# Attention row sums: accumulators folded to 16 rows by adding transfers instead of products with ones

## The chip, the core and the metric

The kernel runs on one core of a Trainium2 chip. The core has TensorE (matrix products, in the profile PE, with PEld for its weight loads), VectorE (DVE), ScalarE (ACT), GpSimd (POOL) and SyncE (SP), each with its own instruction stream, and 16 DMA engines. The engines meet only through semaphores. The metric is the device time of one execution in microseconds. The kernel before takes 3034.02 us, the median of 3 runs (3029.51 to 3037.72).

## The reference

Input is `x`, 4 images of 56 x 56 pixels and 256 channels. Layer 0 is group norm, self-attention over the 3136 pixels with 8 heads of 32, a projection, and a residual; layer 1 is group norm and a row-wise sigmoid attention with a residual. The change is in layer 0's attention:

```python
qkv = jnp.einsum('bhwc,cd->bhwd', x, w_qkv)
qkv = qkv.reshape(b, h * w, 3, nh, hd).transpose(2, 0, 3, 1, 4)
q, k, v = (qkv[0], qkv[1], qkv[2])
attn = jnp.einsum('bnqd,bnkd->bnqk', q * scale, k * scale)
attn = jax.nn.softmax(attn, axis=-1)
out = jnp.einsum('bnqk,bnkd->bnqd', attn, v)
```

Softmax needs, for every query and head, the sum of the exponentials over all 3136 keys. The kernel takes the exponentials with a fixed shift and divides at the end.

## The kernel before

Three stages follow one another: group norm with the q, k and v products (`part_a`), attention (`part_b`), and the projection with layer 1 (`last_stage`). The change is in `part_b`.

A **unit** is 448 queries of one group of 4 heads of one image: 7 x 2 x 4 = 56 units, numbered u. Keys lie on the partitions, in tiles of 128: a unit has 24 full tiles (kt 0 to 23) and half a tile. An even unit u and the odd unit after it share one tile for their two halves, so a pair has 49 **steps** (PAIR = 49): kt 0 to 24 in the even unit, where 24 is the shared tail, and kt 0 to 23 in the odd one. In each step

- TensorE makes the scores of 4 heads in `scores` (L1325, the tail L1335), and two steps later (LAG = 2) adds the weighted values into `out_ps` (L1343);
- ScalarE takes the exponentials, head 0 first (448 columns) and then heads 1 to 3 (1344 columns), into one of 8 buffers `prob` (RING = 8), the tail into `prob_tail` (L1583). In step kt = 1 it also copies the output of the unit before (L1408);
- VectorE adds the tile of 128 x 1792 exponentials into one of two accumulators, `total` (one of 3, by u) and `other` (one of 2), L1398 for the first two adds and L1402 for the rest: 21 adds a unit. Tile 23 (BY_DMA) and the tail are added by transfers.

What is left is a sum over the 128 partitions. At the boundary of two units GpSimd issues, in this order: the transfer that adds tile 23 into `other` (L1727, it waits for VectorE's add of tile 21), the one that adds the 64 rows of the tail into `total` (L1733), then, for the unit before that, `fetch_sums` (L1744 and L1746, to DRAM and back, to have the 1792 sums as 128 x 14), the merge of `other` into `total` (L1740), and `spread_inverse` (L1751, and four loads L1756 that spread each head's inverse over 32 partitions). Each of them waits on GpSimd for what it needs, and what stands behind waits with it.

Two units later, in step kt = 2 (SUMS_AT), TensorE multiplies the merged `total` with ones (L1372), into a bank of `scores`, and ScalarE copies the result to `sums` (L1413) between its two exponentials of that step. In step 3 TensorE's scores wait for the copy. VectorE takes the reciprocal after its add of tile 9 (INVERT_AT, L1660) and multiplies the output after tile 17 (SCALE_AT, L1418). Tile 7 of a unit is written to the `prob` buffer that L1727 reads. The last two units take their sums apart from this, unit 54 in step 13 of unit 55 (LATE_SUMS), unit 55 after the loop.

SyncE loads queries for each unit, keys and values for each group of 7 units, in 5 pieces, and stores the outputs.

## Time and profile before

| what | value |
|---|---|
| median of 3 runs | 3034.02 us |
| the profiled execution | 3037.13 us, its span 3035.4 us |
| TensorE busy | 2959.2 us (97%) |
| VectorE busy | 2677.9 us (88%) |
| ScalarE busy | 2678.3 us (88%) |
| GpSimd busy | 485.9 us (16%) |
| DMA bytes | 353.03 MB, mean 116 GB/s |
| chain that ended last, by engine | PE 49%, ACT 31%, issue 14%, DVE 3% |

Busy shares are over the whole span, of which attention is the stretch from about 340 to 2750 us. In the chain "issue" is time in which nothing that the profile shows was waited for. Matrix products are pipelined and their ends are modelled, so TensorE's 97% doesn't say that it is full. TensorE's granted clock is at its full level throughout attention. A row in time of an engine gives start, length, line, output and inputs, a count, and in brackets the idle time before it with what ended it.

### The profile page before, as it was taken

The page shows a single profiled execution, that of the slowest core. Times are in us where ns is not written, and L with a number is a line of the kernel's source. Part 1 is how long each engine was busy: PE and PEld are TensorE (multiplying, and loading weights), DVE is VectorE, ACT ScalarE, POOL GpSimd, SP SyncE. Part 2 cuts the span into 40 slices and gives each one's busy share as a digit, 9 for nine tenths or more (in the row PEclk, how much of TensorE's full clock was granted, in tenths as well). Part 3 has the DMA queues.
Part 4 walks back from the last instruction along what each step waited for, and adds up shares of the span by engine and source line. Part 5 has one row for each costly group of instructions (what it writes and reads, how often), then busy time and mean ns, then how long its engine had stood idle before and what let it go on. Part 6 is the DMA issues. An engine that isn't in the chain of part 4 may idle for free.

```text
span 3035.4 us, 76764 instructions
## 1 busy us (share of the span) xinstructions
PE 2959.2 (97%) x32412; PEld 1396.2 (46%) x32412; DVE 2677.9 (88%) x1958; ACT 2678.3 (88%) x3389; POOL 485.9 (16%) x637
## 2 busy tenths in 40 slices
PE   7998999999999999999999999999999999997999
PEld 6887333333333333333333333333333333335887
DVE  5664899999999999999999999999999999996654
ACT  5555999999999999999999999999999999993444
POOL 2222011111111111111111111111111111114220
PEclk9999999999999999999999999999999999998999
DMA  8789443364336433643364336333633445344432
GB/s 306 299 315 356 109 80 71 67 149 81 72 69 149 80 73 69 149 79 72 70 149 81 73 68 149 72 79 71 146 75 72 73 87 132 70 70 152 152 92 74
DMA packets 155086, 353.03 MB, mean 116 GB/s; under 512 B 22888, under 2 KB 120128, under 8 KB 153728
## 3 DMA queue, kind: packets, MB, share of 16 engines
q0 software_dynamic: 32336, 139.74, 26.5%
q1 hardware_dynamic: 122416, 208.51, 19.9%
q8 instruction: 250, 4.10, 0.5%
q14 instruction: 84, 0.69, 0.1%
HBM read 118.22 MB, written 103.80 MB: 73 GB/s over the span
## 4 chain that ended last, share of the span: by engine, by line
PE 49%; ACT 31%; issue 14%; DVE 3%; POOL 1%; DMA 1%; ACTq 0%; SPq 0%; POOLq 0%; DVEq 0%
ACT b_prob L1583 29%; PE b_out L1343 19%; PE b_scores L1325 16%; PE c_bank L267 2%; PE c_bank L268 2%; PE c_bank L269 2%; PE b_scores L1372 2%; PE b_scores L1335 1%; ACT b_prob_tail L1583 1%; DVE b_total L1402 1%; PE a_bank L267 1%; POOL a_xn_low L552 1%; PE a_bank L269 1%; PE a_bank L268 1%; PE c_bank L915 1%
## 5 line engine op out<-in xcount | busy, mean ns | idle before, releaser
L1583 ACT ACTIVATE b_prob<-b_scores 128x448 f32<-128x448 f32 (+1 forms) x2688 | 2291.9, 918 | 31.2 <-PE b_scores L1325 18.2
L1343 PE MATMUL b_out<-b_prob,b_v_st 128*32 128x448 f32 x10752 | 1289.0, 551 | 0.2 <-ACT b_prob L1583 0.2
L1325 PE MATMUL b_scores<-b_q_st,b_k_st 32*128 32x448 f32 x16128 | 1188.1, 395 | 12.5 <-ACT b_prob L1583 7.4
L1325 PEld LDWEIGHTS b_scores<-b_q_st,b_k_st 32*128 32x128 f32 x16128 | 667.8, 183 | 1012.5 <-ACT b_prob L1583 892.2
L1402 DVE TENSOR_TENSOR b_total<-b_total,b_prob 128x1792 f32<-128x1792 f32 x560 | 1128.1, 2014 | 0.0
L1402 DVE TENSOR_TENSOR b_other<-b_other,b_prob 128x1792 f32<-128x1792 f32 x505 | 1019.2, 2018 | 6.8 <-ACT b_prob L1583 1.0
L1343 PEld LDWEIGHTS b_out<-b_prob,b_v_st 128*32 128x32 f32 x10752 | 218.2, 108 | 421.7 <-issue 415.8
L1727 POOL DMA_DIRECT2D b_other<-b_prob x55 | 49.5, 900 | 1059.4 <-ACT b_prob L1583 1059.4
L1398 DVE TENSOR_TENSOR b_other<-b_prob 128x1792 f32<-128x1792 f32 x56 | 113.4, 2026 | 95.8 <-ACT b_prob L1583 95.8
L971 ACT ACTIVATE c_fg<-c_bank,c_bias_fg 32x448 f32<-32x448 f32 x56 | 35.1, 626 | 119.5 <-PE c_bank L269 118.8
L1756 POOL DMA_DIRECT2D b_inv<-inv_scratch x216 | 108.3, 507 | 139.9 <-DMA inv_scratch<-b_inv_few 139.9
L612 DVE SCALAR_TENSOR_TENSOR a_parts<-a_bank,a_parts 128x448 fp32r<-128x448 f32 x112 | 69.8, 623 | 63.1 <-ACT a_parts L508 63.1
L1398 DVE TENSOR_TENSOR b_total<-b_prob 128x1792 f32<-128x1792 f32 x56 | 113.2, 2021 | 13.6 <-ACT b_prob L1583 12.9
L1746 POOL DMA_DIRECT2D b_inv_few<-sums_scratch x54 | 31.0, 575 | 468.6 <-DMA sums_scratch<-b_sums 457.1
L267 PE MATMUL a_bank<-a_xn_high,a_w_high 128*128 128x448 f32 x224 | 86.5, 386 | 10.1 <-POOL a_xn_low L552 9.8
L1017 POOL TENSOR_TENSOR c_att_low<-c_att,c_att_high 128x896 fp32r<-128x896 f32 x28 | 64.8, 2323 | 151.1 <-ACT c_att_high L960 151.1
L1073 DVE TENSOR_TENSOR c_yn_low<-c_yn,c_yn_high 128x896 fp32r<-128x896 f32 x28 | 30.6, 1093 | 64.8 <-ACT c_yn_high L965 64.8
L508 ACT ACTIVATE a_parts<-a_bank 128x448 fp32r<-128x448 f32 x112 | 61.1, 545 | 28.9 <-PE a_bank L269 22.3
L268 PE MATMUL a_bank<-a_xn_low,a_w_high 128*128 128x448 f32 x224 | 82.9, 370 | 0.0
L269 PE MATMUL a_bank<-a_xn_high,a_w_low 128*128 128x448 f32 x224 | 82.9, 370 | 0.0
L1751 POOL DMA_DIRECT2D inv_scratch<-b_inv_few x54 | 30.6, 566 | 314.2 <-DVE b_inv_few L1660 306.2
L552 POOL TENSOR_TENSOR a_xn_low<-a_xn,a_xn_high 128x896 fp32r<-128x896 f32 x28 | 59.4, 2123 | 77.2 <-ACT a_xn_high L489 77.2
(151 smaller groups left out, 2246.2 us busy)
## 6 DMA issues: line engine op xcount, KB each, us to landing
b_other<-b_prob POOLq DMA_DIRECT2D x55, 896.0 KB, 6.6
b_total<-b_other POOLq DMA_DIRECT2D x55, 896.0 KB, 6.5
q_scratch<-a_parts SPq DMA_DIRECT2D x56, 448.0 KB, 7.5
k_scratch<-a_parts SPq DMA_DIRECT2D x56, 448.0 KB, 7.3
b_q_st<-q_scratch SPq DMA_DIRECT2D x56, 448.0 KB, 3.4
b_total<-b_prob_tail POOLq DMA_DIRECT2D x55, 448.0 KB, 9.4
a_x_in<-in_x SPq DMA_DIRECT2D x28, 448.0 KB, 8.1
xT_scratch<-a_xT SPq DMA_DIRECT2D x4, 3136.0 KB, 10.3
```

What stands on the lines that cost most here:

```text
L267: nc.tensor.matmul(out, lh, rh, start=first, stop=False)
L268: nc.tensor.matmul(out, lh, rl, start=False, stop=False)
L269: return nc.tensor.matmul(out, ll, rh, start=False, stop=last)
L552: nc.gpsimd.tensor_tensor(xn_low[:, :, s], xn[:, c % XR], xn_high[:, :, s].bitcast(F32), ALU.subtract) \
L612: v.scalar_tensor_tensor(out=parts[:, n, 1, :], in0=bank_q[i % 3][:, 0:CW], scalar=SCALE, in1=parts[:, n, 0, :].bitcast(F32), op0=ALU.mult ...
L1017: nc.gpsimd.tensor_tensor(att_low[n % SPLITS][:], att[:, n % AR], att_high[n % SPLITS][:].bitcast(F32), ALU.subtract).then_inc(att_split, 1)
L1325: last = nc.tensor.matmul(scores[:, bank_of(side, h), 0:CW], k_st[g][ks][rows, cols], q_st[rows, slot, qs, :], start=n == 0, stop=n == len ...
L1343: last = nc.tensor.matmul(out_ps[h * HD:(h + 1) * HD, 0:CW], v_st[g][:, of, h * HD:(h + 1) * HD], probs[:, h, :], start=first, stop=done)
L1398: nc.vector.tensor_tensor(out, prob[:, ring(kt - 1)], prob[:, ring(kt)], ALU.add).then_inc(added, 1)
L1402: nc.vector.tensor_tensor(out, out, prob[:, ring(kt)], ALU.add).then_inc(added, 1)
L1583: nc.scalar.activation(into[:, to, :], scores[:, of, 0:CW], ACT.Exp, bias=-SHIFT).then_inc(exps, 1)
L1756: pool.dma_start(inv[h * HD:(h + 1) * HD, :], d["inv"][u, h:h + 1].broadcast_to([HD, CW])) \
```

## The change

For units 0 to 53 the products with ones and ScalarE's copy are gone. After the merge GpSimd issues three transfers that add rows of `total` to others (`fold_rows`): rows 64 to 127 to rows 0 to 63, 32 to 63 to 0 to 31, and 16 to 31 to 0 to 15. The 16 rows left are stored to DRAM (`store_sums`). At the next boundary they come back into the space of `sums` as 64 partitions of 16 x 28 numbers (`load_sums`), VectorE adds the 16 and takes the reciprocal, now of 64 x 28. The first fold is issued ahead of `spread_inverse`, the other two and the store after it. VectorE's first add of a unit now waits for the store of the sums three units before, where it waited for their products. The last two units are as before.

```diff
-    SUMS_AT, INVERT_AT, SCALE_AT = 2, 9, 17
+    INVERT_AT, SCALE_AT = 9, 17
+    FOLDS = 3
...
+    few_rows = sums[0:SPREAD].rearrange("p (r n) -> p r n", r=FOLDED)
+    inv_few = second("inv_few", [SPREAD, HG * CW // SPREAD])
...
-                        v = unit_at(u, kt - 1, SUMS_AT, LATE_SUMS)
-                        if v is not None:
-                            pe.wait_ge(sum_copied, START + v + 1)
+                        if sums_by_products(u, kt - 1):
+                            pe.wait_ge(sum_copied, START + LAST[0] + 1)
                         score(n)
-                        v = unit_at(u, kt, SUMS_AT, LATE_SUMS)
-                        if v is not None:
+                        if sums_by_products(u, kt):
                             pe.wait_ge(exps, START + 2 * (NK + n))
-                            merged_sums(pe, v, (n + 1) % 2)
+                            merged_sums(pe, LAST[0], (n + 1) % 2)
...
-                    v = unit_at(u, kt, SUMS_AT, LATE_SUMS)
-                    if v is not None:
-                        if v:
-                            act.wait_ge(sums_stored, 16 * v)
-                        copy_sums(act, nc.scalar.copy, v, (n + 1) % 2)
+                    if sums_by_products(u, kt):
+                        act.wait_ge(reduced, START + LAST[0])
+                        copy_sums(act, nc.scalar.copy, LAST[0], (n + 1) % 2)
...
-                            dve.wait_ge(summed, START + 1 + u - 2)
+                            dve.wait_ge(sums_stored, 16 * (u - 2))
...
                             dve.wait_ge(sums_loaded, 16 * (v + 1))
+                            if v:
+                                dve.wait_ge(inv_stored, 16 * v)
+                            nc.vector.tensor_reduce(inv_few[:], few_rows.rearrange("p r n -> p n r"), AX.X, ALU.add) \
+                                .then_inc(reduced, 1)
+                            dve.wait_ge(reduced, START + v + 1)
                             nc.vector.reciprocal(inv_few[:], inv_few[:]).then_inc(inverted, 1)
...
+                def fold_rows(u, step):
+                    rows = P >> (step + 1)
+                    if step:
+                        pool.wait_ge(folded, 16 * (FOLDS * u + step))
+                    else:
+                        pool.wait_ge(merged, 16 * (u + 1))
+                    pool.dma_start(total[0:rows, u % 3], total[rows:2 * rows, u % 3], accum_op=ALU.add).then_inc(folded, 16)
+
+                def store_sums(u):
+                    pool.wait_ge(folded, 16 * FOLDS * (u + 1))
+                    pool.dma_start(d["sums"][u], total[0:FOLDED, u % 3].rearrange("p h t -> p (h t)")).then_inc(sums_stored, 16)
+
+                def load_sums(u):
                     pool.wait_ge(sums_stored, 16 * (u + 1))
+                    pool.wait_ge(reduced, START + u)
+                    pool.dma_start(few_rows, d["sums"][u].rearrange("r (p n) -> p r n", p=SPREAD)).then_inc(sums_loaded, 16)
...
                 for u in range(1, UNITS):
                     merge_last_tiles(u - 1)
                     if u > 1:
-                        fetch_sums(u - 2)
+                        load_sums(u - 2)
                     merge_accumulators(u - 1)
+                    if u - 1 < LAST[0]:
+                        fold_rows(u - 1, 0)
                     if u > 1:
                         spread_inverse(u - 2)
+                    if u - 1 < LAST[0]:
+                        for step in range(1, FOLDS):
+                            fold_rows(u - 1, step)
+                        store_sums(u - 1)
```

GpSimd's queue at one boundary, before (`b_` marks the tiles of attention):

```order
L1727 DMA b_other<-b_prob 128x1792 [waits b_added,b_exps]
L1733 DMA b_total<-b_prob_tail 64x1792 [waits b_added]
L1744 DMA sums_scratch<-b_sums 4x448 [waits b_sum_copied]
L1746 DMA b_inv_few<-sums_scratch 128x14 [waits b_sums_stored]
L1740 DMA b_total<-b_other 128x1792 [waits b_merged,b_last_merged,b_tile_merged]
L1751 DMA inv_scratch<-b_inv_few 128x14 [waits b_inverted]
L1756 DMA b_inv<-inv_scratch 32x448 [waits b_scaled,b_inv_stored]
L1756 DMA b_inv<-inv_scratch 32x448 x3
```

and the same boundary after the change, up to the first transfer of the next one:

```order
L1738 DMA b_other<-b_prob 128x1792 [waits b_added,b_exps]
L1744 DMA b_total<-b_prob_tail 64x1792 [waits b_added]
L1768 DMA b_sums<-sums_scratch 64x16x28 [waits b_reduced,b_sums_stored]
L1751 DMA b_total<-b_other 128x1792 [waits b_merged,b_last_merged,b_tile_merged]
L1759 DMA b_total<-b_total 64x1792 [waits b_merged]
L1772 DMA inv_scratch<-b_inv_few 64x28 [waits b_inverted]
L1777 DMA b_inv<-inv_scratch 32x448 [waits b_scaled,b_inv_stored]
L1777 DMA b_inv<-inv_scratch 32x448 x3
L1759 DMA b_total<-b_total 32x1792 [waits b_folded]
L1759 DMA b_total<-b_total 16x1792 [waits b_folded]
L1763 DMA sums_scratch<-b_total 16x1792 [waits b_folded]
L1738 DMA b_other<-b_prob 128x1792 [waits b_added,b_exps]
```

The store and load of one unit's sums no longer follow each other; the load no longer waits for ScalarE; three folds and a store have come in, the first of them ahead of the inverse's store.

VectorE around its work on the sums, after the add of tile 9, before:

```order
L1402 TENSOR_TENSOR b_total<-b_total,b_prob 128x1792 [waits b_added,b_exps]
L1402 TENSOR_TENSOR b_other<-b_other,b_prob 128x1792 [waits b_added,b_exps]
L1660 RECIPROCAL b_inv_few<-b_inv_few 128x14 [waits b_sums_loaded]
L1402 TENSOR_TENSOR b_total<-b_total,b_prob 128x1792 [waits b_added,b_exps]
L1402 TENSOR_TENSOR b_other<-b_other,b_prob 128x1792 [waits b_added,b_exps]
```

and after:

```order
L1411 TENSOR_TENSOR b_total<-b_total,b_prob 128x1792 [waits b_added,b_exps]
L1411 TENSOR_TENSOR b_other<-b_other,b_prob 128x1792 [waits b_added,b_exps]
L1668 TENSOR_REDUCE b_inv_few<-b_sums 64x28 [waits b_inv_stored,b_sums_loaded]
L1671 RECIPROCAL b_inv_few<-b_inv_few 64x28 [waits b_reduced]
L1411 TENSOR_TENSOR b_total<-b_total,b_prob 128x1792 [waits b_added,b_exps]
```

The reduction stands ahead of the reciprocal, and takes the wait for the loaded sums.

ScalarE in steps 1 to 3 of a unit, before:

```order
L1408 COPY b_att<-b_out 128x448 [waits b_pv_done,b_att_stored0]
L1583 ACTIVATE b_prob<-b_scores 128x448 [waits b_added,b_pv_done,b_scored]
L1413 COPY b_sums<-b_scores 128x448 [waits b_summed,b_sums_stored]
L1583 ACTIVATE b_prob<-b_scores 128x1344
L1583 ACTIVATE b_prob<-b_scores 128x448 [waits b_added,b_pv_done,b_scored]
```

and after:

```order
L1590 ACTIVATE b_prob<-b_scores 128x1344
L1417 COPY b_att<-b_out 128x448 [waits b_pv_done,b_att_stored0]
L1590 ACTIVATE b_prob<-b_scores 128x448 [waits b_added,b_pv_done,b_scored]
L1590 ACTIVATE b_prob<-b_scores 128x1344
L1590 ACTIVATE b_prob<-b_scores 128x448 [waits b_added,b_pv_done,b_scored]
```

The copy of the sums between the two exponentials is gone.

## Rows read from the trace of the kernel before

**Rows 1.** The page: chain that ended last, shares of the span by line.

```profile
ACT b_prob L1583 29%; PE b_out L1343 19%; PE b_scores L1325 16%; PE c_bank L267 2%; PE c_bank L268 2%; PE c_bank L269 2%; PE b_scores L1372 2%; PE b_scores L1335 1%; ACT b_prob_tail L1583 1%; DVE b_total L1402 1%; PE a_bank L267 1%; POOL a_xn_low L552 1%; PE a_bank L269 1%; PE a_bank L268 1%; PE c_bank L915 1%
```

**Rows 2.** VectorE in time: start, us, engine, line, names, count, [idle before <-releaser].

```profile
703.96 2.03 DVE L1398 TENSOR_TENSOR b_other<-b_prob 128x1792 f32<-128x1792 f32 x1 [3.08 <-ACT b_prob L1583]
745.89 2.03 DVE L1398 TENSOR_TENSOR b_other<-b_prob 128x1792 f32<-128x1792 f32 x1 [0.38 <-ACT b_prob L1583]
790.65 2.03 DVE L1398 TENSOR_TENSOR b_other<-b_prob 128x1792 f32<-128x1792 f32 x1 [3.08 <-ACT b_prob L1583]
```

**Rows 3.** ScalarE in time, an even unit's first row, then an odd unit's three.

```profile
742.87 9.63 ACT L1583 ACTIVATE b_prob<-b_scores 128x1344 f32<-128x1344 f32 x11
...
1480.20 0.58 ACT L1583 ACTIVATE b_prob<-b_scores 128x448 f32<-128x448 f32 x1
...
1481.47 1.30 ACT L1583 ACTIVATE b_prob<-b_scores 128x1344 f32<-128x1344 f32 x1
1483.28 11.94 ACT L1583 ACTIVATE b_prob<-b_scores 128x448 f32<-128x448 f32 x14 [0.52 <-PE b_scores L1325]
```

**Rows 4.** TensorE in time, tiles 2 and 3 of the same odd unit.

```profile
1478.95 0.88 PE L1325 MATMUL b_scores<-b_q_st,b_k_st 32*128 32x448 f32 x12
...
1480.73 0.94 PE L1343 MATMUL b_out<-b_prob_tail,b_v_st 128*32 128x448 f32 x8
...
1482.35 0.88 PE L1325 MATMUL b_scores<-b_q_st,b_k_st 32*128 32x448 f32 x12
```

**Rows 5.** Groups by shape (count, busy us, mean ns), then VectorE in time in one unit.

```profile
L601 DVE TENSOR_REDUCE a_chunk_max<-a_bank 128x1 f32<-128x448 f32 x28 | 17.2, 615 | 3.2 <-PE a_bank L395 3.2
L1073 DVE TENSOR_TENSOR c_yn_low<-c_yn,c_yn_high 128x896 fp32r<-128x896 f32 x28 | 30.6, 1093 | 64.8 <-ACT c_yn_high L965 64.8
...
1572.50 2.03 DVE L1398 TENSOR_TENSOR b_other<-b_prob 128x1792 f32<-128x1792 f32 x1 [1.56 <-ACT b_prob L1583]
...
1586.25 0.23 DVE L1660 RECIPROCAL b_inv_few<-b_inv_few 128x14 f32<-128x14 f32 x1
...
1601.82 0.62 DVE L1418 TENSOR_TENSOR b_att<-b_att,b_inv 128x448 f32<-128x448 f32 x1
```

**Rows 6.** GpSimd in time over one boundary.

```profile
742.21 0.91 POOL L1727 DMA_DIRECT2D b_other<-b_prob  x1 [19.97 <-ACT b_prob L1583]
743.87 0.83 POOL L1733 DMA_DIRECT2D b_total<-b_prob_tail  x1 [0.76 <-DVE b_total L1402]
...
763.17 2.01 POOL L1756 DMA_DIRECT2D b_inv<-inv_scratch  x4 [2.44 <-DMA inv_scratch<-b_inv_few]
```

**Rows 7.** Transfers issued at that boundary: count, KB, median us from issue to landing.

```profile
b_other<-b_prob POOLq DMA_DIRECT2D x1, 896.0 KB, 6.5
b_total<-b_prob_tail POOLq DMA_DIRECT2D x1, 448.0 KB, 9.4
...
b_total<-b_other POOLq DMA_DIRECT2D x1, 896.0 KB, 6.9
```

**Rows 8.** Queues (packets, MB, share): 709.3 to 710.9 us, its load, whole span.

```profile
q0 software_dynamic: 32, 0.01, 5.7%
...
b_inv_few<-sums_scratch POOLq DMA_DIRECT2D x1, 7.0 KB, 1.9
...
q1 hardware_dynamic: 122416, 208.51, 19.9%
```

**Rows 9.** Single microseconds with a 128-row merge, a 64-row merge; last: clock, share, GB/s.

```profile
702.00:703.00 1.00, 1.00 (x16) 0.26 (x12) 0.00 (x0) 0.87 (x2) 0.00 (x0) 1.00 1.22 229
...
704.00:705.00 1.00, 1.00 (x16) 0.39 (x12) 1.00 (x1) 1.00 (x2) 0.00 (x0) 1.00 1.17 115
```

**Rows 10.** Transfers issued from 1520 to 1540 us, while keys and values load.

```profile
b_total<-b_other POOLq DMA_DIRECT2D x1, 896.0 KB, 11.3
...
b_total<-b_prob_tail POOLq DMA_DIRECT2D x1, 448.0 KB, 12.1
```

**Rows 11.** ScalarE in time, tile 7 of a unit during such a load.

```profile
2141.57 3.34 ACT L1583 ACTIVATE b_prob<-b_scores 128x448 f32<-128x448 f32 x4 [2.36 <-DMA b_other<-b_prob]
```

## What I expected, on record before the changed kernel ran

> **What bounds the kernel now.** I read the page first, then the chain of waits, then the order in time of each engine over two units, then the transfers. The chain goes through ScalarE's exponentials (29%) and the products around them (19% and 16%) [rows 1]. In attention, from about 340 to 2750 us of the span of 3035.4, ScalarE has hardly a gap: a step is one exponential of 448 columns and one of 1344, 1.70 us together (14 exponentials, 7 steps, in the 11.94 us from 1483.28 in [rows 3]). A pair of units lasts 86.69 us (703.96 to 790.65 in [rows 2]); its 49 steps are 83.3 and two output copies 0.8. The rest is what this change touches, and gaps ahead of the shared tail, which stay.
>
> In each unit, inside tile 2, ScalarE waits for the sum products and copies them: its first exponential began at 1480.20, its second at 1481.47, 1.27 later, where one after the other takes 0.42 (the step of 1.70 less the second's 1.29). That is 0.85 us. In an odd unit it then waits another 0.52 for the scores of tile 3 [rows 3], since TensorE has the sum products and two sets of weighted values between two score tiles [rows 4].
>
> VectorE is nearly as full. It waits only ahead of its add of tile 3: 3.08 us in the odd unit, 0.38 in the even one [rows 2]. Its own work is 86.69 - 3.46 = 83.23 us a pair. GpSimd only issues transfers, in order, and mostly waits for them.
>
> **What goes.** Units 2 to 55 lose the products and the copy. Even unit: 0.85. Odd unit: in [rows 4] the tail's values would begin at 1479.76 (0.81 after the scores at 1478.95, as in any step) instead of 1480.73. What follows on TensorE comes 0.97 sooner, and tile 3's scores reach ScalarE at 1482.31 instead of 1483.28. ScalarE is free at 1480.20 + 1.70 = 1481.9, so it still waits 0.4 and gains 0.97. A pair gains 1.82 and becomes 84.87. With 27 even and 27 odd units: 27 x 1.82 = 49.1 us, if nothing takes the place. The last two units keep their products.
>
> **VectorE.** A reduction of 64x448 numbers to 64x28 comes in each unit, and the reciprocal has 28 columns instead of 14 and waits for it. A reduction of 448 columns took 615 ns [rows 5]; I take 0.61. The reciprocal took 0.23 us with 14 columns [rows 5]; with 28 it costs between nothing and 0.23 more, I take 0.09, since most of so short an instruction is not its columns. With 0.06 for the wait between them the unit's extra is 0.76 us. Lower bound 0.6 (the reduction alone), upper 1.25 (1093 ns, a pass over 896 columns in [rows 5], and the rest as above). VectorE's pair becomes 83.23 + 1.52 = 84.75, ScalarE's is 84.87: ScalarE stays the bound by 0.12 us. At 0.82 a unit they are even, at 1.25 VectorE sets 85.73.
>
> The pair isn't level. From odd to even unit ScalarE will need 41.93 - 0.85 = 41.08 us, VectorE 41.55 + 0.76 = 42.31: it enters the even unit 1.23 late, and makes this good in the longer even one.
>
> **The transfer that ScalarE waits for.** Tile 7 takes the buffer that the boundary's first transfer reads (`b_other<-b_prob`), and this one waits for VectorE's add of tile 21. In the even unit it was issued at 742.21 and took 6.5 us [rows 6, 7], so it landed at 748.7. ScalarE begins tile 3 at 742.87 + 1.29 and tile 7 four steps later, at 751.0: spare 2.3. Of this 0.85 goes with the copy and 0.76 with VectorE, 0.7 stays. In the odd unit the same reckoning has 5.0 - 0.97 - 0.76 - 1.23 = 2.0. So there is no wait in an ordinary unit.
>
> **The fold on GpSimd's queue.** S is the issue of the boundary's first transfer (742.21). What stands behind what is in the order shown above.
> - Tail rows land at 743.87 + 9.4 = S+11.1 [rows 6, 7]. The load of the sums goes through behind them; the merge is issued at S+11.1, where it had to wait for the sums' store until S+12.3 before.
> - The load has 1024 runs of 112 B. No row has that. The load of 7 KB in 56 B runs is 32 packets, 5.7% of 16 engines over 1.6 us, 46 ns each, four runs a packet [rows 8]. At four runs a packet 1024 runs take 0.7 us an engine; at the mean of SP's queue, 79 ns (19.9% of 16 x 3035.4 us over 122416 packets) [rows 8], for each single run, 5.1 us. I take 1.5, nearer the small runs. It lands at S+13.6. The reduction is due at S+17.0 (745.89 + 13.7 as from 1572.50 to 1586.25 in [rows 5], less the 0.38 that vanishes). Covered; at 5.1 it is 0.3 late.
> - The merge lands at 11.1 + 1.5 + 6.9 [rows 7] = S+19.5.
> - Folds of 64, 32 and 16 rows follow one another. The nearest row: the 128-row merge moves 229 GB/s, the 64-row one 115 [rows 9], so half the rows take the same 4 us. Lower bound, bytes at 229 GB/s: 2.0, 1.0 and 0.5 us, each with the 2.5 that such a transfer takes beside its 4.0. Upper bound: 6.5 each. In that row source and target are the same 64 partitions; in the first fold they are different halves. I take 4.5 each.
> - First fold landed S+24.0. The store of the inverse stands behind it, landed about S+24.8. The four loads of `b_inv` are issued by S+26.8 (2.0 us in [rows 6]) and landed by S+28.9. VectorE wants them at S+33.4 (29.3 after tile 3's add [rows 5], plus 0.76 less 0.38): spare 4.5. At all upper bounds they are 1.1 late.
> - Second and third fold S+31.3 and S+35.8, store issued S+36.5. The next boundary comes at S+41.1 or, after the other unit, S+43.8: spare 4.6 at least. At all upper bounds the store is issued at S+46.1, after both.
>
> The Trainium skill (SBUF — State Buffer, section "Door 1: The DMA port swizzle") says that a transfer's bandwidth goes by the ports that its partitions reach, and that partitions 0 to 31 reach as many as 0 to 63. The halved rate in [rows 9] agrees. By that rule the second fold would take half of the first's time to move; by the upper bound above just as long. The chain would end near my value and not near S+46.1.
>
> The Trainium skill (DMA: Bandwidth & Descriptors, section "Specifications") asks for 512 B or more for line rate. It speaks against the new load of 112 B runs. The 56 B runs in [rows 8] landed in 1.9 us all the same, but there were only 128. What it would do here is the rival of late sums.
>
> **Where the cover is thin.** While keys and values of the next group come in, transfers are slow: after 1523 (an even unit) the tail rows took 12.1 us and the merge 11.3 [rows 10], and ScalarE waited at tile 7 in all three such even units, at most 2.36 us [rows 11]. There are 3 even and 3 odd such units. In an even one the tail lands at S+13.8, the merge near 13.8 + 2 + 11.3 = S+27, the first fold at 32, the last `b_inv` at 37, over 3 us late, and VectorE has no slack left for it. I charge 3 us for each even one and 1 for each odd one, where the spare is larger: 12 us.
>
> **Sum.** 3037.1 (the profiled execution, 1.7 over its span) - 49.1 + 12 = 3000.0. That execution is 3.1 over the median of the runs, so 2997 us. Ahead of the loop and from the last units' products on nothing changes.
>
> **Rivals.**
> - *VectorE becomes the bound* (late sums or a dear reduction). For: a margin of 0.12 us a pair. Against: the row of a reduction of just this length. At 1.25 us a unit 27 x 0.86 = 23 us: 3020; with the load at its upper bound another 0.3 a unit, 16: 3036.
> - *GpSimd's queue becomes the bound, slower than before.* With folds of 6.5 each and a load of 3 the store is issued at S+44.0; the next boundary's first transfer waits behind it, and ScalarE's tile 7 behind that. A pair takes 88.0, 27 x 3.1 = 84 us over 2997: 3081. It decides from a chain of 42.5 us. For: the one row with half the partitions. Against: my own chain has 4.6 us to spare.
> - *Full gain*: the slow units cost nothing more, 2985.
> - *Not what it says*: the waits on the sums stay. Against it stands the order, where TensorE and ScalarE lose these rows.
>
> **How the numbers follow.** Forecast 0.57, own range 2989 to 3011; VectorE 0.19; GpSimd's queue 0.15; full gain 0.09. The range 2984 to 3045 leaves out the queue's case and little else. About 0.3%, 9 us, is what a measurement of this kernel can tell from none. Faster, under 3025: forecast, full gain and half of VectorE's, 0.75. Within 9 us of 3034: 0.09. Slower: 0.16.
>
> **What would show it.** Right: pairs near 85 us; ScalarE's two exponentials of tile 2 close together, and 0.4 of waiting for tile 3's scores in odd units; VectorE's wait ahead of tile 3's add gone in the even unit, small in the odd; reduction near 0.6; folds landing in 4 to 5; GpSimd waiting some 5 us for VectorE at the boundary. Wrong: in ordinary units VectorE waiting for `b_sums` or `b_inv`, ScalarE waiting at tile 7, or GpSimd going from the sums' store straight to the next boundary's transfer.

## The result, and the profile after

The changed kernel took 3053.5 us (median of 4 runs, 3052.3 to 3056.4). The kernel before, run beside it, took 3033.3 (4 runs, 3029.5 to 3037.7). The ratio is 1.0067, with a 95% interval of 1.0050 to 1.0085. The forecast was 2997 us, and the range ended at 3045. The kernel became slower by 20 us where a gain of 37 was forecast: the sign was wrong, and the time lies outside the range. The profiled execution has a span of 3050.2 us at a granted clock of 0.99, against 3035.4 before.

The page of the changed kernel: busy time, the queue of the software transfers, and the chain by line, which answers to [rows 1].

```profile
PE 2926.3 (96%) x31980; PEld 1386.8 (45%) x31980; DVE 2732.7 (90%) x2012; ACT 2653.3 (87%) x3335; POOL 629.2 (21%) x799
...
q0 software_dynamic: 41840, 194.71, 39.3%
...
ACT b_prob L1590 24%; PE b_out L1350 15%; PE b_scores L1332 13%; DMA b_other<-b_prob 3%; DVE b_other L1411 3%; DVE b_total L1411 3%; PE c_bank L271 2%; PE c_bank L272 2%; PE c_bank L273 2%; PE a_bank L271 1%; PE b_scores L1342 1%; ACT b_prob_tail L1590 1%; POOL a_xn_low L556 1%; PE a_bank L273 1%; PE a_bank L272 1%
```

ScalarE's exponentials have fallen from 29% to 24% of the chain. A transfer, `b_other<-b_prob`, now stands in it with 3%, and so do VectorE's adds. The waits by engine name two things that were not there or were small before. Columns are: who waited for whom, us in total, times, the longest.

```profile
ACT b_prob L1590 <- PE b_scores L1332: 48.7, 65, 1.4
...
PE b_out L1350 <- ACT b_att L1417: 35.9, 55, 0.8
...
ACT b_prob L1590 <- DMA b_other<-b_prob: 27.0, 15, 5.4
```

The last row is ScalarE at tile 7. In the kernel before it was 3.7 us in two units, the largest part of it the 2.36 of [rows 11]; with a wait of 0.88 at tile 7 that the profile puts down to TensorE (shown below) it was 4.6. The second row is new: in 55 units TensorE waits 0.65 us for ScalarE's copy of the outputs. The first was 18.2 us in 33 times before.

Where the time went, by pairs of units (from one shared tail to the next on ScalarE, 27 intervals in each trace). A quiet pair took 86.60 to 86.70 us before and takes 86.12 now. So the change gives 0.5 us a pair and not 1.82, some 13 us in all. Four pairs in which keys of the next group are loaded took 92.12, 90.47, 93.08 and 94.06 us; three of them took 87.90, 87.39 and 90.39 before. Over 86.15 the four are 25.1 us, and over 86.65 the three were 5.7: 19.4 more. The smaller waits at tile 7, all but 2.80, 4.59, 5.30 and 5.40, are 8.9 us. The sum is -13.5 + 19.4 + 8.9 = +14.8. The stretch from the first tail to the last grew from 2344.9 to 2358.9 us, by 14.0.

The new wait in time. TensorE, then ScalarE, over steps 1 to 3 of an odd unit; the names are as in [rows 4] and [rows 3].

```profile
783.10 0.88 PE L1332 MATMUL b_scores<-b_q_st,b_k_st 32*128 32x448 f32 x12
784.62 0.96 PE L1350 MATMUL b_out<-b_prob_tail,b_v_st 128*32 128x448 f32 x8 [0.65 <-ACT b_att L1417]
785.37 0.96 PE L1350 MATMUL b_out<-b_prob,b_v_st 128*32 128x448 f32 x8
786.26 0.88 PE L1332 MATMUL b_scores<-b_q_st,b_k_st 32*128 32x448 f32 x12
```

```profile
783.94 0.54 ACT L1417 COPY b_att<-b_out 128x448 f32<-128x448 f32 x1
784.35 1.76 ACT L1590 ACTIVATE b_prob<-b_scores 128x448 f32<-128x448 f32 x2
787.20 3.43 ACT L1590 ACTIVATE b_prob<-b_scores 128x448 f32<-128x448 f32 x4 [1.09 <-PE b_scores L1332]
```

The tail's values begin 1.52 after the scores, not 0.81 as in any step: they write where ScalarE still copies the last unit's output, until 784.48. Before, the tail's values began 1.78 after the scores [rows 4], behind the sum products. The products had hidden this wait. ScalarE's row for the same copy in the unit of [rows 3] and [rows 4], in the kernel before, shows it:

```profile
1479.79 0.54 ACT L1408 COPY b_att<-b_out 128x448 f32<-128x448 f32 x1
```

It ends at 1480.33, after the 1479.76 at which the forecast had the tail's values begin. Only 0.26 of the forecast 0.97 came, and ScalarE's wait for tile 3's scores grew from 0.52 to 1.09 instead of falling to 0.4. In an even unit it waits 0.33 where it had not waited before.

VectorE around the reduction, in a quiet unit:

```profile
716.58 1.00 DVE L1668 TENSOR_REDUCE b_inv_few<-b_sums 64x28 f32<-64x448 f32 x1
717.62 0.32 DVE L1671 RECIPROCAL b_inv_few<-b_inv_few 64x28 f32<-64x28 f32 x1
```

The reduction took 1.00 us, where [rows 5] have 615 ns for as many columns. The reciprocal took 0.32, as forecast.

GpSimd over one ordinary boundary, to be read beside [rows 6], and the landing of what it issued:

```profile
742.21 0.89 POOL L1738 DMA_DIRECT2D b_other<-b_prob  x1 [7.45 <-DVE b_other L1411]
743.87 0.84 POOL L1744 DMA_DIRECT2D b_total<-b_prob_tail  x1 [0.77 <-DVE b_total L1411]
745.63 0.89 POOL L1768 DMA_DIRECT2D b_sums<-sums_scratch  x1 [0.92 <-issue]
753.89 0.89 POOL L1751 DMA_DIRECT2D b_total<-b_other  x1 [7.37 <-issue]
760.53 0.83 POOL L1759 DMA_DIRECT2D b_total<-b_total  x1 [5.75 <-DMA b_total<-b_other]
...
776.46 0.52 POOL L1763 DMA_DIRECT2D sums_scratch<-b_total  x1 [3.31 <-DMA b_total<-b_total]
784.77 0.89 POOL L1738 DMA_DIRECT2D b_other<-b_prob  x1 [7.79 <-DVE b_other L1411]
```

```profile
b_total<-b_total POOLq DMA_DIRECT2D x1, 448.0 KB, 4.7
...
b_total<-b_total POOLq DMA_DIRECT2D x1, 224.0 KB, 4.2
...
b_sums<-sums_scratch POOLq DMA_DIRECT2D x1, 112.0 KB, 8.6
b_total<-b_total POOLq DMA_DIRECT2D x1, 112.0 KB, 3.8
```

The folds landed in 4.7, 4.2 and 3.8 us (forecast 4.5 each); the store was issued at S+34.3 (forecast S+36.5), and then GpSimd waited 7.79 us for VectorE. Its queue is not the bound. The load of the sums landed S+3.4+8.6 = S+12.0, and no reduction waited for it.

Last, the place where most of the time went: a unit in which keys and values load. Of the changed kernel: SyncE's first loads, GpSimd's first transfer, its landing, and ScalarE at tile 7.

```profile
1526.85 0.81 SPq L1172 DMA_DIRECT2D b_k_st<-k_scratch  x2
...
1529.66 0.89 POOL L1738 DMA_DIRECT2D b_other<-b_prob  x1 [7.54 <-DVE b_other L1411]
...
b_other<-b_prob POOLq DMA_DIRECT2D x1, 896.0 KB, 12.5
...
1542.26 1.73 ACT L1590 ACTIVATE b_prob<-b_scores 128x448 f32<-128x448 f32 x2 [5.40 <-DMA b_other<-b_prob]
```

The same unit of the kernel before:

```profile
1521.66 0.80 SPq L1168 DMA_DIRECT2D b_k_st<-k_scratch  x2
...
1523.36 0.91 POOL L1727 DMA_DIRECT2D b_other<-b_prob  x1 [19.99 <-ACT b_prob L1583]
...
b_other<-b_prob POOLq DMA_DIRECT2D x1, 896.0 KB, 9.3
...
1532.80 13.46 ACT L1583 ACTIVATE b_prob<-b_scores 128x448 f32<-128x448 f32 x16 [0.88 <-PE b_out L1343]
```

The transfer landed at 1523.36 + 9.3 = 1532.7, just as this wait at tile 7 ended, though the profile names TensorE.

Call the time from SyncE's first key load to GpSimd's `b_other` transfer the lead. It was 1.70 us and is 2.81. The keys are released by TensorE; the transfer waits for VectorE's add of tile 21, which now ends later. With a lead of 1.70 the 896 KB landed in 9.3 us, with 2.81 in 12.5, and ScalarE waited 5.40 for them.

Such a wait costs more than its own length. TensorE stands idle through it, 5.19 us here. The next rows are stretches of the changed kernel (busy time of PE, PEld, DVE, ACT and POOL, each with its count, then TensorE's granted clock, the DMA share and GB/s), and ScalarE behind the wait:

```profile
1537.00:1542.00 5.00, 0.66 (x8) 0.00 (x0) 3.89 (x2) 0.00 (x0) 0.00 (x0) 0.77 1.06 249
1542.00:1547.00 5.00, 4.14 (x32) 1.78 (x32) 2.87 (x2) 3.45 (x4) 0.89 (x1) 0.54 0.99 262
...
1544.40 1.73 ACT L1590 ACTIVATE b_prob<-b_scores 128x448 f32<-128x448 f32 x2 [0.42 <-PE b_scores L1332]
1547.15 25.53 ACT L1590 ACTIVATE b_prob<-b_scores 128x448 f32<-128x448 f32 x30 [1.02 <-PE b_scores L1332]
```

The clock was 1.00 (2.4 GHz) until 1537 and again from 1547. In between it was 0.77 and then 0.54, the second stretch nearly all at the lower of its two levels, 1.2 GHz. The first score tile behind the wait took 1.49 us instead of 0.88, and ScalarE waited 0.42 and 1.02 us more for scores. Behind the four long waits this came to 1.36, 1.35, 1.44 and 2.47 us, 6.6 in all, a part of the 19.4. The removal alone (below) has a wait of 2.08 behind which the clock stayed at 1.00, and its pair is longer by no more than that wait. In the kernel before it happened behind the one wait of 2.36, with 1.35 us: the granted clock was 0.50 from 2144 to 2146, so it was not at its full level throughout attention, as was said ahead of the forecast.

### The profile page after: what moved, and what is told of

The parts are those of the page before. It is cut to its first block, busy times and chain, and to the rows that moved or that the text cites. A ratio compares the mean times of both kernels' runs of the same rounds, so it can differ in the third digit from the quotient of the medians.

```text
span 3050.2 us, 76017 instructions
## 1 busy us (share of the span) xinstructions
PE 2926.3 (96%) x31980; PEld 1386.8 (45%) x31980; DVE 2732.7 (90%) x2012; ACT 2653.3 (87%) x3335; POOL 629.2 (21%) x799
## 4 chain that ended last, share of the span: by engine, by line
PE 40%; ACT 26%; issue 21%; DVE 7%; DMA 4%; POOL 1%; ACTq 0%; SPq 0%; DVEq 0%; POOLq 0%
ACT b_prob L1590 24%; PE b_out L1350 15%; PE b_scores L1332 13%; DMA b_other<-b_prob 3%; DVE b_other L1411 3%; DVE b_total L1411 3%; PE c_bank L271 2%; PE c_bank L272 2%; PE c_bank L273 2%; PE a_bank L271 1%; PE b_scores L1342 1%; ACT b_prob_tail L1590 1%; POOL a_xn_low L556 1%; PE a_bank L273 1%; PE a_bank L272 1%
## 5 line engine op out<-in xcount | busy, mean ns | idle before, releaser
L1759 POOL DMA_DIRECT2D b_total<-b_total x162 | 132.5, 818 | 566.9 <-DMA b_total<-b_other 363.6
L1751 POOL DMA_DIRECT2D b_total<-b_other x55 | 48.9, 890 | 483.1 <-issue 474.0
```

Of the source, the lines that this page charges most:

```text
L1759: pool.dma_start(total[0:rows, u % 3], total[rows:2 * rows, u % 3], accum_op=ALU.add).then_inc(folded, 16)
```

## The experiments

Times are medians; each ratio is against the kernel before on the same chip.

### Is the small gain the hidden wait, and is the rest the reduction or the folds?

The first theory, T: the removal is worth only what the output copy leaves of it. Then the loss must come from what was added: from VectorE, being late by the reduction (V), or from the folds' transfers.

**The removal alone.** The kernel before without the sum products and the copy of sums in units 2 to 55:

```diff
-                        v = unit_at(u, kt, SUMS_AT, LATE_SUMS)
+                        v = LAST[0] if u == UNITS - 1 and kt == LATE_SUMS else None
...
-                    pool.wait_ge(sum_copied, START + u + 1)
-                    pool.dma_start(d["sums"][u], sums[0:P:HD, :])
+                    pool.wait_ge(merged, 16 * (u + 1))
+                    pool.dma_start(d["sums"][u], total[0:P:HD, u % 3, 0, :])
```

> The kernel before, with the sum products and ScalarE's copy of them left out for units 0 to 53, and nothing put in their place: GpSimd's small store takes four rows of the accumulator instead of the copied sums, so the divisors are not the sums. Theory T (TensorE's first weighted values of a unit wait for ScalarE's copy of the output, and the products had filled that wait): a pair of units falls only from 86.6 to about 86.0 us, ScalarE waits about 1.1 us for tile 3's scores in odd units and 0.35 in even ones; with somewhat longer waits at tile 7 while keys load the kernel takes 3018 to 3024. The sum on record (1.82 a pair): 2984. Theory F (the folds' transfers are what eats the gain, and the removal itself is worth what was said): 2984 too.

It took 3021.3 us, 0.9963 (0.9949 to 0.9977). Quiet pairs are 86.09 to 86.31, as after the whole change. Its waits:

```profile
ACT b_prob L1583 <- PE b_scores L1325: 42.1, 58, 1.4
PE b_out L1343 <- ACT b_att L1408: 35.9, 55, 0.8
...
ACT b_prob L1583 <- DMA b_other<-b_prob: 5.7, 4, 2.1
```

TensorE's wait of 35.9 us in 55 is there with neither folds nor reduction. The removal gives 11.0 us and not 49.1. The rest of the change costs 3053.5 - 3021.3 = 32 us.

**The change without its reduction.** The reciprocal takes the first of the sixteen rows, not their sum:

```diff
-                            nc.vector.tensor_reduce(inv_few[:], few_rows.rearrange("p r n -> p n r"), AX.X, ALU.add) \
-                                .then_inc(reduced, 1)
-                            dve.wait_ge(reduced, START + v + 1)
-                            nc.vector.reciprocal(inv_few[:], inv_few[:]).then_inc(inverted, 1)
+                            nc.vector.reciprocal(inv_few[:], few_rows[:, 0, :]).then_inc(inverted, 1)
```

> The changed kernel, with VectorE's reduction left out: the reciprocal is taken of the first of the 16 loaded rows, so the divisors are wrong. All transfers stay. Theory V (VectorE's 1.06 us a unit make the transfer of tile 23 late, and ScalarE waits for it at tile 7): those waits fall from 27 us in total to below 10, time 3028 to 3036. Theory F (the folds' traffic does it): the waits stay above 20 us, time 3048 to 3054.

3024.7 us, 0.9976 (0.9966 to 0.9986): 29 us less than with it. It lies below the 3028 to 3036 expected. The load pairs fell to 87.2 to 87.6, and tile 7 waited 7.6 us in all. One instruction of 1.00 us, 54 times, costs 29 us of 32.

**The change without its folds** (the sums come from the first 16 of 128 rows, so most of each sum is left out):

```diff
-                    if u - 1 < LAST[0]:
-                        fold_rows(u - 1, 0)
...
-                        for step in range(1, FOLDS):
-                            fold_rows(u - 1, step)
```

> The changed kernel, with the three folding transfers left out: the first 16 rows of the accumulator are stored as they are, so the sums are wrong. The reduction stays. Theory V: the waits at tile 7 stay near 27 us, time 3047 to 3053. Theory F: they fall below 10 us, time 3028 to 3036.

3047.0 us, 1.0055 (1.0036 to 1.0074). Tile 7 still waits 26.4 us in 14, and the load pairs are 93.50, 94.35 and 93.08. Without the folds 6 us go, which the two intervals do not tell from none, and the loss stays.

**The kernel before with the reduction** (its result used by nobody) and, apart from it, **with the folds**:

```diff
+                            if v:
+                                nc.vector.tensor_reduce(spare[:], inv[0:64].rearrange("p (r n) -> p n r", r=16), AX.X,
+                                                        ALU.add).then_inc(reduced, 1)
+                                dve.wait_ge(reduced, START + v)
```

```diff
                     merge_accumulators(u - 1)
+                    if u - 1 < LAST[0]:
+                        fold_rows(u - 1, 0)
                     if u > 1:
                         spread_inverse(u - 2)
+                    if u - 1 < LAST[0]:
+                        for step in range(1, 3):
+                            fold_rows(u - 1, step)
```

> The kernel before, with one reduction of 64x448 numbers to 64x28 (the same pattern) added on VectorE ahead of the reciprocal, over data that is not used. Theory V: it takes 1.0 us and moves the transfer of tile 23; ScalarE's waits at tile 7 grow from 4.6 us in total to 10 or more, the spare of 2.3 us in ordinary units falls to about 1.2 and covers it, time 3038 to 3044. Theory F: VectorE has 3.46 us a pair of idle time, the time stays within 3 us of 3034.

> The kernel before, with the three folding transfers added behind the merge and the inverse as in the changed kernel; the products still run and then count rows more than once, so the sums are wrong. Theory V (VectorE's reduction is what costs; the folds cost a few us): ScalarE's waits at tile 7 stay near 5 us, 3033 to 3039. Theory F: above 3045.

With the reduction: 3047.9 us, 1.0052 (1.0036 to 1.0069), more than was expected of it. With the folds: 3032.9, 1.0000 (0.9990 to 1.0009), where 3033 to 3039 was expected. So the folds' 784 KB a unit cost nothing beside a VectorE that has room, and the reduction costs 16 us even where VectorE had 3.46 us of waiting in a pair. Its load pairs are 93.34, 92.86 and 91.72, where the lead is 2.7 us:

```profile
1524.86 0.81 SPq L1168 DMA_DIRECT2D b_k_st<-k_scratch  x2
...
1527.59 0.91 POOL L1733 DMA_DIRECT2D b_other<-b_prob  x1 [20.00 <-DVE b_other L1404]
...
b_other<-b_prob POOLq DMA_DIRECT2D x1, 896.0 KB, 12.4
```

Before, the releaser of this transfer was ScalarE; now it is VectorE, one microsecond later.

### Is it the stride or the number of results that makes the reduction dear?

In the change it reads each of its 28 sums over 16 numbers that lie 28 columns apart. This kernel reads 16 neighbours instead (so it adds the wrong sixteen), with the rest unchanged:

```diff
-                            nc.vector.tensor_reduce(inv_few[:], few_rows.rearrange("p r n -> p n r"), AX.X, ALU.add) \
+                            nc.vector.tensor_reduce(inv_few[:], sums[0:SPREAD].rearrange("p (n r) -> p n r", r=FOLDED), AX.X, ALU.add) \
```

> The changed kernel with VectorE's reduction taken over 16 neighbouring numbers instead of 16 numbers 28 apart, all else the same (it sums other numbers than it should). If the stride of 112 B makes the reduction slow: 0.6 us, as the 448 columns of the kernel before. If it is the number of outputs, 28 instead of one: 1.0 us as with the stride. The time of the kernel follows: 3030 to 3040 or 3053.

```profile
L1668 DVE TENSOR_REDUCE b_inv_few<-b_sums 64x28 f32<-64x448 f32 x54 | 32.6, 604 | 0.0
```

604 ns against 996 in the change: with neighbours, 28 results cost no more than the one of [rows 5] (615, on 128 partitions of a tile of TensorE's results). The stride is what costs 0.39 us. But the one execution took 3048.0 us (span 3045.2) and not the 3030 to 3040 expected of the short reduction, still some 14 more than the kernel before. Its quiet pairs are 86.1, and its load pairs are 93.02, 92.05 and 93.20:

```profile
1523.91 0.80 SPq L1172 DMA_DIRECT2D b_k_st<-k_scratch  x2
...
1526.34 0.89 POOL L1738 DMA_DIRECT2D b_other<-b_prob  x1 [7.15 <-DVE b_other L1411]
...
b_other<-b_prob POOLq DMA_DIRECT2D x1, 896.0 KB, 12.0
...
1538.45 1.73 ACT L1590 ACTIVATE b_prob<-b_scores 128x448 f32<-128x448 f32 x2 [4.52 <-DMA b_other<-b_prob]
```

The lead is 2.43, the landing 12.0, the wait 4.52. So a reduction at the forecast's own price would not have saved the forecast.

### Take the keys out of the transfer's way

**Held back.** SyncE starts the next keys only when the boundary's first two transfers have landed, in the change and in the kernel before:

```diff
+            elif hold:
+                sp.wait_ge(last_merged, 16 * first)
             load.load_k(sp, b, 1)
...
                     if more:
+                        if hold:
+                            sp.wait_ge(last_merged, 16 * u)
                         load.load_k(sp, b + 1, 0)
```

> The changed kernel, with SyncE's loads of keys and values for the next group held back until the boundary's two merges into the accumulators have landed. Theory K (the 5 us waits at tile 7 come from the key loads: VectorE is 1.1 us later, SyncE is not, and so the transfer of tile 23 starts 2.8 us after the first key load instead of 1.7 and shares the engines with more of them): the transfer lands in about 7 us in those units too, the waits at tile 7 fall from 27 us to about 10, time 3034 to 3040. Rival L (VectorE's lateness alone does it, the key loads are incidental): waits above 20 us, time 3048 or more.

> The kernel before, with the same hold on the key loads. Theory K: its 4.6 us of waits at tile 7 go, 3027 to 3031, no more. Rival L: no change, 3034.

The kernel before lost its last waits: 3027.5 us, 0.9985 (0.9976 to 0.9995), every pair 86.3 to 86.7. The change did not gain: 3056.5, 1.0075 (1.0058 to 1.0092). That expectation failed. Three rows of its waits say why:

```profile
DVE b_att L1431 <- DMA b_inv<-inv_scratch: 19.8, 6, 4.2
ACT b_prob L1594 <- DMA b_other<-b_prob: 14.6, 9, 4.3
PE b_scores L1346 <- DMA b_q_st<-q_scratch: 13.4, 3, 5.4
```

The held keys, one block of loads still, now slow the inverse and the queries. The collision was displaced and not removed. The same with 8 rows on 128 partitions (one fold more, a reduction of 112 columns of 338 ns):

```diff
-FOLDED = 16
-SPREAD = 64
+FOLDED = 8
+SPREAD = 128
...
-    FOLDS = 3
+    FOLDS = 4
```

> The changed kernel with keys held back, folded once more (8 rows) and the sums loaded as 128 partitions of 8 x 14 numbers, so that VectorE reduces 112 columns instead of 448. Computes the sums in full. Theory V: the reduction takes 0.25 to 0.35 us instead of 1.0, the transfer of tile 23 is on time, the waits at tile 7 nearly go; what is left is the gain of the run without products and of the held keys: 3014 to 3022. GpSimd's chain grows by one fold of about 4.3 us and still ends ahead of the boundary (it had 7.5 us). If the chain overruns: above 3030.

3051.8 us, 1.0063 (1.0039 to 1.0088): missed, in part for the same reason, with 18.8 us of VectorE waiting for `b_inv` in 6. The other part is GpSimd's queue, which has one fold more. Three of the waits at tile 7, 8.6 of 11.6 us (2.03, 3.38 and 3.18), follow a transfer that GpSimd issued straight behind the store of the sums, with no wait for VectorE:

```profile
1268.42 0.96 POOL L1742 DMA_DIRECT2D b_other<-b_prob  x1
```

So with a fourth fold, beside held keys, the queue did overrun.

**In pieces.** One of the five pieces of the keys goes out in each of five units, behind the store of the output, some 7.9 us ahead of the next boundary's first transfer:

```diff
-                    if more:
+                    if more and not spread:
                         load.load_k(sp, b + 1, 0)
...
+                if spread and b and l < PIECES:
+                    load.load_k(sp, b, 1, [l])
+                if spread and more and NC <= l < NC + PIECES:
+                    load.load_k(sp, b + 1, 0, [l - NC])
```

> The changed kernel, with the keys and values of the next group no longer loaded in one go at a boundary but one of the five pieces per unit, issued behind the output's store, which is when a unit's folds are nearly over. All else as in the changed kernel. Theory K2 (the big losses of the changed kernel are key loads that meet GpSimd's transfers, wherever they meet; holding them back only moved the meeting to the inverse and to the queries): no pair above 88 us, no waits for b_inv or queries, and what stays is the small waits at tile 7 from VectorE's lateness, 1 us in about ten pairs: 3028 to 3034. Rival: VectorE's own work bounds and the time stays above 3045.

> The kernel before with the keys in pieces in the same way. Theory K2: its 4.6 us of waits at tile 7 go and nothing comes for them, as with the held loads: 3026 to 3030. If the pieces cost something in each unit: above 3033.

The change with keys in pieces took 3024.8 us, 0.9977 (0.9968 to 0.9987): 28.6 less than the change alone and below the 3028 to 3034 expected, with the reduction at 0.99 us as it was. No pair is over 87.3, and the transfer at 1519.24 landed in 6.9. The kernel before gained 4.7: 3027.7, 0.9988 (0.9978 to 0.9998). This settles where the 20 us went. The lateness of VectorE costs little by itself: 6.2 us of waits at tile 7 stay, in 8 units. It costs much because the transfer that waits for VectorE falls behind a block of loads.

### Take the output copy out of TensorE's way

**Eight rows and keys in pieces**, as a base:

> The changed kernel with keys in pieces, folded to 8 rows and loaded as 128 partitions of 8 x 14, so that the reduction takes 0.34 us instead of 1.0. Theory V with K2: VectorE is on time too, all pairs near 86.1, waits at tile 7 below 4 us in total, 3014 to 3020. Rival (GpSimd's longer chain, now five folds and loads that meet it): above 3028.

3023.3 us, 0.9971 (0.9961 to 0.9980). It missed 3014 to 3020. Quiet pairs are 86.1, as with 16 rows: a shorter reduction buys nothing there. One pair is 90.29, with a wait of 2.69 at tile 7; the transfer it waits for was again issued straight behind the store of the sums, at 2035.02, so it is GpSimd's longer queue. The two forms thus swap time on VectorE for time on GpSimd.

**The same with the last weighted values one step sooner**, so that ScalarE copies the outputs in step 0 of the next unit, and the first values of that unit find the bank free:

```diff
+                    if n < STEPS and u and kt == 0:
+                        values(n - 2)
+                        values(n - 1)
+                    elif n < STEPS and u and kt == 1:
+                        if u % 2:
+                            tail_values(n - 1)
+                        else:
+                            values(n - 1)
...
-                    if u and kt == LAG - 1:
+                    if u and kt == 0:
```

> The kernel of the eight rows and keys in pieces, with TensorE's order changed at a unit's start: the last weighted values of the unit before come one step sooner, ScalarE copies the output in step 0 instead of 1, and the tail's and the first tile's values follow in steps 1 and 2. Theory T (TensorE's wait for the output copy cost what the removed products gave back): TensorE's waits for the copy, 36 us in all, go; ScalarE waits about 0.3 us once a unit instead of 1.1 and 0.35; a pair falls by 0.6 to 0.8, the kernel to 2994 to 3004. Rival: steps are bound by TensorE at 1.70 us anyway and the order only moves the gap: within 4 us of the kernel without it.

3001.7 us (3001.1 to 3005.5), 0.9901 (0.9885 to 0.9918). Quiet pairs are 85.37. No wait of TensorE for `b_att` is left, and ScalarE's waits for scores are a third of what they were:

```profile
ACT b_prob L1613 <- PE b_scores L1339: 15.2, 61, 1.4
...
ACT b_prob L1613 <- DMA b_other<-b_prob: 8.0, 6, 2.7
```

This is the lowest median here, 31 us under the kernel before on the same chip (3032.4) and 52 under the change, and it computes the whole reference. With sixteen rows and their strided reduction instead, all else the same:

> The changed kernel with keys in pieces and the early last values, but with its own three folds and the reduction of 448 columns. Theory V: ScalarE is 0.75 us a pair quicker, VectorE still needs about 85.3 a pair, as much as ScalarE's 85.4, so the transfer of tile 23 is late oftener and the waits at tile 7 grow above 12 us: 3006 to 3014, slower than e13. If VectorE's 1.3 us a pair don't matter: within 3 us of e13.

3006.6 us, 0.9908 (0.9891 to 0.9924), quiet pairs 85.4. The waits at tile 7 are 7.2 us in all, not above 12. The intervals of the ratios overlap, so the number of rows is not told apart. The reduction of 1.00 us does not make VectorE the bound even at 85.4 a pair.

**The removal alone with the sooner values**, keys in one block:

> The kernel before without products and copy, as in e1 (the divisors are not the sums), and with TensorE's early last values and ScalarE's output copy in step 0. Keys in one go as before. Theory T (the wait for the output copy is the whole of what the removal's gain fell short by, 1.34 us a pair): a pair goes from 86.1 to 85.4 as in e13, some 20 us under e1: 2999 to 3004. If the sum on record was right about everything but this wait: 2984 to 2988.

3012.1 us, 0.9934 (0.9917 to 0.9950), where 2999 to 3004 was expected. The quiet pairs are 85.37 to 85.48 as the theory has it. Against 86.6 before that is 1.2 us a pair of the 1.82 forecast; 0.6 is still missing, and ScalarE now waits 0.21 us for scores behind the copy in every unit. But the load pairs are 89.52, 90.82 and 91.44, although VectorE has no reduction at all:

```profile
1505.70 0.80 SPq L1168 DMA_DIRECT2D b_k_st<-k_scratch  x2
...
1508.33 0.91 POOL L1742 DMA_DIRECT2D b_other<-b_prob  x1 [19.99 <-ACT b_prob L1599]
...
b_other<-b_prob POOLq DMA_DIRECT2D x1, 896.0 KB, 12.1
...
1520.55 3.35 ACT L1599 ACTIVATE b_prob<-b_scores 128x448 f32<-128x448 f32 x4 [3.89 <-DMA b_other<-b_prob]
```

Here the keys come sooner and not the transfer later. The lead is 2.63, and the wait is as with a late VectorE. That takes the lead, and not the reduction as such, for the cause. The leads and landings of one even unit in six kernels, the one near 1520 us, each read as above:

```
kernel                              lead us   landed in   wait at tile 7
before                              1.70      9.3         0.88
removal alone                       1.70      9.9         1.69
change, reduction in a row          2.43      12.0        4.52
removal alone, sooner values        2.63      12.1        3.89
before with reduction               2.73      12.4        4.96
change                              2.81      12.5        5.40
```

Each kernel has three such units. With the leads of 1.7 (the first two rows) they landed in 9.3 to 10.8 us, with the leads of 2.4 to 2.8 (the other four) in 10.8 to 12.5. These are two groups; within the second, more lead did not always mean a later landing (11.5, 12.4 and 11.1 with 2.7; 12.2, 12.0 and 11.9 with 2.4).

## Why the prediction was wrong, step by step

- **What goes: wrong, and the first cause of the missing gain.** The step "the tail's values would begin at 1479.76 (0.81 after the scores at 1478.95, as in any step)" failed. In this step, unlike any other, the values wait for ScalarE's output copy. The change's row has 0.65 of waiting, and [rows 4] hide it under the products. The removal was put at 49.1 us; it measured 11.0, and 0.5 a pair. Moving the copy gives another 0.73 us a pair, 86.10 to 85.37, and 3023.3 to 3001.7 in time. That makes 1.2 of the forecast 1.82; what holds the last 0.6 was not tried.
- **VectorE: the reduction was mis-sized.** 0.61 was taken for what measured 1.00, although the stated upper bound of 1.25 held it. The row of [rows 5] reads neighbouring columns, the change reads every 28th column; the experiment in a row gave 604 ns. The reciprocal was right (0.32). VectorE did not become the bound: it kept 0.9 us of waiting in a quiet pair.
- **The charge for load units: the step that turned the sign.** "I charge 3 us for each even one and 1 for each odd one", 12 us in all, on the reason that `b_inv` comes late. It didn't: VectorE waited 0.8 us for it once in the whole kernel. Without the reduction it did come late, by 5.4 us at most and 16.6 in 6 units, and those pairs still took only 87.2 to 87.6. The first transfer came late. Its spare at tile 7 had been worked out for an ordinary landing of 6.5 us, and in these units it was taken as landing the same number of microseconds after its issue whatever the issue did. But the lead over it grew by 1.1 us, and its landing by 3.2. Four pairs cost 19.4 us more than before, some 5 of them through TensorE's lower clock behind the long waits, which no term of the forecast had.
- **"So there is no wait in an ordinary unit": wrong by 8.9 us.** The spare of 0.7 us in the even unit rested on one landing of 6.5 us. The transfer's median is 7.0 in the change, against 6.6, and at 828.41 it was 8.4. ScalarE waited 0.2 to 1.3 us in 11 units. Why the same transfer lands in 6.6 at one boundary and in 8.4 at the next is not settled. Its rate hardly differed at first: counted from the issue, 229 and 229 GB/s in the third and fourth microsecond at the slower one, 229 and 222 at the faster.
- **GpSimd's queue: right.** The folds (4.7, 4.2, 3.8 against 4.5 each), the load of 112 B runs (covered), the store's issue (S+34.3 against S+36.5) and the spare (7.8 us waiting for VectorE against 4.6 at least) came as worked out, or better. Where the forecast has the load of the sums land at S+13.6, its own terms give 11.1 + 1.5 = 12.6, and it landed at S+12.0. The rival of a full queue did not come true with three folds; with four it did in some units. The folds alone cost nothing.
- **The rivals.** The slower time had been given to GpSimd's queue alone. The mechanism that came true, a transfer that falls behind SyncE's loads once VectorE is later, was described under "where the cover is thin" but priced as a fixed toll, without asking what the toll depends on.

One rule of the Trainium skill bears on the mis-sized term, and the runs agree with it. In the experiment in a row each partition reads neighbours, and the reduction took 604 ns; at a stride of 28 numbers of 4 bytes it took 996. SBUF — State Buffer, section "Door 1: The DMA port swizzle", says that SBUF has lines of 16 bytes and that each access which crosses to a new line pays a penalty. By that rule every number of the strided reduction pays, and three of four in a row do not. The size of the difference is from the runs: 0.39 us over 448 numbers. That it comes from the lines was not tried apart from the stride.

That section's rule on ports, weighed in the prediction, is not decided by the folds. They landed in 4.7, 4.2 and 3.8 us for 448, 224 and 112 KB, so most of each is not its bytes.

## What to carry to other kernels

Before an operation is counted as gained, look for what the next instruction on its engine would have waited for anyway. The trace of before shows no wait there, because the operation covers it; one has to ask which buffer the next one writes, and who still reads it; ScalarE's copy stood in the trace, at 1479.79 to 1480.33. And a landing time of a transfer is not a property of the transfer: where another queue starts a block of loads close to it, ask what a microsecond of lateness does to their order. Here the loads that were due much later did best in pieces, away from the boundary: 28.6 us of the change's time.

## What the runs showed of the hardware that was not expected

- A reduction of 448 float32 columns to 28 results took 604 ns from neighbouring columns and 996 at a stride of 28 columns; 112 columns to 14 results at a stride of 14 took 338.
- GpSimd's transfer of 896 KB landed in 6.9 us with no loads about, and in 9.3, 12.0, 12.1, 12.4 and 12.5 with SyncE's key loads ahead by 1.70, 2.43, 2.63, 2.73 and 2.81 us; over all three even units of these kernels and of the removal alone, 9.3 to 10.8 and 10.8 to 12.5. With SyncE's loads 1.1 us further ahead it lost 3.2 in the unit shown. What of this is the engines' queues and what the memory's ports was not tried.
- Three accumulating transfers a unit, 784 KB and 12.7 us from issue to landing in all, cost no measurable time (1.0000, 0.9990 to 1.0009) while GpSimd's queue had room.
- After TensorE had stood idle for 5.19 us its granted clock was 0.77 and 0.54 over the two stretches of 5 us from 1537, against 1.00 before and behind them, and ScalarE waited 1.44 us for scores on top of the 5.40.
